# Attention scores from packed halves of q and k in two fp32r passes, with a new order of steps

**Profile.** The page is one execution under the profiler, slowest core; times in us unless marked ns, Lnnn a source line. Parts: engine busy times, 40 slices in busy tenths (PEclk is TensorE's granted clock), DMA queues, the critical chain, the costliest instruction groups (busy, mean ns, idle before and its releaser), DMA issues.

```text
span 222.5 us, 4280 instructions
## 1 busy us (share of the span) xinstructions
PE 192.8 (87%) x1700; PEld 151.9 (68%) x1700; DVE 133.6 (60%) x264; ACT 98.8 (44%) x141; POOL 110.3 (50%) x113
## 2 busy tenths in 40 slices
PE   5857999799989989998997957897979989997990
PEld 2654597565876659696896515675768878786980
DVE  0332630577733195077451498778996999869742
ACT  3231015813378636581636302566365366283321
POOL 8100000526026265462158451494949754988981
PEclk9996569999999999999999996999999999999797
DMA  5962205850506000000200500000000000000021
GB/s 183 304 125 49 49 0 174 326 75 0 194 0 100 1 3 3 5 6 0 74 0 0 191 0 0 0 0 0 4 0 0 3 23 1 0 27 0 25 72 47
DMA packets 4851, 11.47 MB, mean 52 GB/s; under 512 B 672, under 2 KB 3168, under 8 KB 4192
## 3 DMA queue, kind: packets, MB, share of 16 engines
q1 hardware_dynamic: 4832, 11.21, 17.9%
HBM read 8.00 MB, written 1.05 MB: 41 GB/s over the span
## 4 chain that ended last, share of the span: by engine, by line
PE 51%; DVE 24%; ACT 6%; POOL 6%; issue 6%; DMA 5%; SPq 2%; POOLq 0%; DVEq 0%; ACTq 0%
PE banks L1024 5%; PE banks L903 5%; PE banks L973 5%; PE banks L905 5%; PE banks L904 5%; PE banks L1002 4%; DVE n L840 3%; DMA qk_x<-nmT 3%; PE banks L979 3%; DVE vr L859 3%; DVE stats L754 3%; PE banks L1040 2%; PE banks L937 2%; DVE nm L733 2%; PE banks L1193 2%
## 5 line engine op out<-in xcount | busy, mean ns | idle before, releaser
L624 POOL TENSOR_SCALAR_AFFINE_SELECT probs<-probs 128x512 f32<-128x512 f32 (+1 forms) x24 | 18.8, 792 | 56.6 <-ACT probs L482 56.6
L733 DVE TENSOR_REDUCE nm<-banks 128x4 f32<-128x1024 f32 (+1 forms) x24 | 28.0, 1218 | 29.6 <-PE banks L979 29.6
L482 ACT ACTIVATE probs<-banks 128x1024 f32<-128x1024 f32 x24 | 23.0, 1025 | 8.5 <-PE banks L1002 8.5
L676 POOL TENSOR_TENSOR vc<-vc,route 128x1024 f32<-128x1024 f32 x8 | 18.9, 2368 | 9.2 <-DVE route L853 9.2
L635 POOL TENSOR_TENSOR rstd<-var_eps,neg_half 128x2 f32<-128x2 f32 (+2 forms) x18 | 13.2, 733 | 18.9 <-DVE var_eps L761 18.8
L973 PE MATMUL banks<-qk_x 16*128 16x128 f32 (+1 forms) x256 | 16.6, 391 | 3.0 <-DMA qk_x<-qk_sb 2.0
L686 POOL TENSOR_TENSOR zT_l<-where,vT_l 128x1024 fp32r<-128x1024 bf16 x8 | 17.2, 2155 | 2.8 <-issue 2.8
L1189 PE MATMUL banks<-eb_h,zT_h 128*128 128x256 f32 x64 | 17.4, 306 | 0.2 <-DVE zT_h L875 0.2
L973 PEld LDWEIGHTS banks<-qk_x 16*128 16x128 f32 x256 | 11.9, 218 | 7.6 <-issue 2.5
L1190 PE MATMUL banks<-eb_l,zT_h 128*128 128x256 f32 x64 | 16.8, 296 | 0.0
L1002 PE MATMUL banks<-qk_x 17*128 17x256 f32 (+1 forms) x256 | 13.7, 340 | 2.7 <-DVE nm L733 1.2
(11 more groups left out here) (152 smaller groups left out, 505.1 us busy)
## 6 DMA issues: line engine op xcount, KB each, us to landing
qk_x<-qk_sb SPq DMA_DIRECT2D x16, 128.0 KB, 4.2
w_raw<-w_dram SPq DMA_DIRECT2D x1, 1152.0 KB, 5.7
probs<-xT_dram SPq DMA_DIRECT2D x4, 256.0 KB, 4.1
gb<-cT_dram SPq DMA_DIRECT2D x1, 1024.0 KB, 7.5
resid<-x_dram SPq DMA_DIRECT2D x1, 1024.0 KB, 10.0
w_raw<-aT_dram SPq DMA_DIRECT2D x1, 1024.0 KB, 4.9
w_raw<-bT_dram SPq DMA_DIRECT2D x1, 1024.0 KB, 4.9
out_dram<-res SPq DMA_DIRECT2D x8, 128.0 KB, 1.9
```

Of the source, the lines that this page charges most:

```text
L482: act.activation(probs[:, g, :], wide("t", b, g)[:], ACT.Exp, scale=HD ** -0.5).then_inc(exped, 1)
L624: pool.affine_select(out=v, in_=v, pattern=[[0, 4 if g < 4 else 8], [1, P]], compare_op=ALU.is_ge, fill=0.0, base=0, channel_multiplier=-1 ...
L676: pool.tensor_tensor(v, v, route[u % TILE_BUFS][:].unsqueeze(1).broadcast_to([P, RANK, EXP]), ALU.mult)\
L733: dve.tensor_reduce(dst, v, AX.X, ALU.max, negate=True).then_inc(maxed, 1)
```

**Timings so far.**

- time, median of 2 runs: 221.83 us (220.94 to 222.72)
- the profiled execution: 224.9 us, its span 222.5 us
- busy, share of the span: TensorE 87%, its weight loads 68%, VectorE 60%, GpSimd 50%, ScalarE 44%
- chain that ended last: TensorE 51%, VectorE 24%, ScalarE 6%, GpSimd 6%, DMA 5%
- mean granted TensorE clock: 0.947 of full speed

**Computes.**

```python
scores = einsum('bhqd,bhkd->bhqk', q, k) / sqrt(16)      # 16 heads, d = 16, 256 x 256, causal
probs = softmax(where(causal, scores, min))
attn = einsum('bhqk,bhkd->bhqd', probs, v)
x = layernorm(x + attn @ w_o.T)
...
x = layernorm(x + retention(x, ctx));  x = layernorm(x + experts(x))
```

**Change tried.** Batch 0 keeps its float32 score products, but two of its four stacking transfers are issued by ScalarE. For batches 1 to 3, ScalarE rounds q and k to float32r (`qk_hk`), VectorE makes the low halves, and ScalarE copies high halves beside them. Operand `qk_a` holds 32 rows a head: (q high, k high) and under it (q low, k high); `qk_b` holds (q high, k low), with the maximum as two rows, high and low, below it. Each float32 score product becomes two float32r products. A batch is stacked by twelve transfers in place of four, and its maxima by four in place of two. Beyond that: the first weights are loaded through ScalarE's queue; twelve opening matmuls on zeros in place of eight, which wait only for a memset of VectorE; the last expert weights get a buffer of their own, so that their load waits for the attention and no longer for the split of the first; and the whole ORDER is new.

```diff
--- before.py
+++ after.py
-WARM = 8
+WARM = 12
...
-    "ws:0 lc ws:1 qk:0 stack:0 xs:1 xs:2 ws:2 qk:1 s:0:0 s:0:1 stack:1 s:0:2 qk:2 mt:0 v:0 v:1 lr stack:2 t:0:0 "
-    "s:1:0 xs:3 le t:0:1 t:0:2 s:1:1 s:1:2 ot:0 mt:1 s:2:0 ws:3 s:2:1 o:0 xk:0 s:2:2 at:0 qk:3 t:1:0 pow:n1:0 wo:0 "
-    "n1:0 t:1:1 t:1:2 v:2 norm:n1:0 stack:3 xt:0 mt:2 xk:1 ot:1 t:2:0 s:3:0 s:3:1 ab:0 t:2:1 o:1 s:3:2 t:2:2 at:1 "
-    "xq:0 mt:3 gate:0 v:3 ot:2 t:3:0 t:3:1 o:2 pow:n1:1 wo:1 n1:1 at:2 norm:n1:1 t:3:2 sx:0 wo:2 xt:1 ot:3 xv:0 n1:2 "
-    "pow:n1:2 o:3 xq:1 norm:n1:2 at:3 gate:1 xt:2 wo:3 n1:3 sx:1 xv:1 pow:n1:3 gate:2 norm:n1:3 xq:2 xt:3 sx:2 ab:1 "
-    "xq:3 sx:3 ra:0 gate:3 ox:0 ra:1 gs:0 ox:1 gm:0 pow:gs:0 ld ga:0 gs:1 ab:2 gm:1 yt:0 w2:0 yt:1 n2:0 w2:1 "
-    "pow:gs:1 lb norm:n2:0 pow:n2:0 yt:2 yt:3 ga:1 n2:1 x2t:0 w2:2 pow:n2:1 n2:2 ab:3 norm:n2:1 ve:0 ve:1 pow:n2:2 "
-    "norm:n2:2 rt:0 w2:3 db:0 pick:0 route:0 route:1 sum:0 x2t:1 vt:0 ex:0 n2:3 pick:1 rt:1 db:1 z:0 x2t:2 sum:1 "
-    "route:2 pick:2 ve:2 ex:1 z:1 d:0 vt:1 rt:2 ve:3 sum:2 route:3 ex:2 d:1 pow:n2:3 db:2 pick:3 n3:0 n3:1 vt:2 rt:3 "
-    "norm:n2:3 pow:n3:0 z:2 sum:3 pick:4 route:4 n3:2 db:3 ve:4 ex:3 d:2 z:3 sum:4 vt:3 route:5 norm:n3:0 pow:n3:1 "
-    "pick:5 rt:4 pow:n3:2 ve:5 db:4 db:5 vt:4 pow:n3:3 z:4 x2t:3 n3:3 ex:4 sum:5 d:3 rt:5 ex:5 ve:6 route:6 pick:6 "
-    "norm:n3:1 pick:7 z:5 route:7 vt:5 pow:n3:4 ve:7 db:6 db:7 sum:6 rt:6 n3:4 d:4 rt:7 ex:6 vt:6 d:5 norm:n3:2 "
-    "sum:7 z:6 vt:7 pow:n3:5 n3:5 norm:n3:3 z:7 ex:7 pow:n3:6 norm:n3:4 d:6 n3:6 norm:n3:5 pow:n3:7 norm:n3:6 "
-    "norm:n3:7 d:7 n3:7 "
+    "ws:0 stack:0 stack:1 ws:1 xs:1 qk:0 xs:2 lr ws:2 qk:1 v:0 s:0:0 s:0:1 v:1 s:0:2 xs:3 mt:0 qk:2 t:0:0 t:0:1 lc "
+    "t:0:2 ws:3 s:1:0 s:1:1 stack:2 ot:0 s:1:2 o:0 mt:1 qk:3 s:2:0 t:1:0 at:0 s:2:1 t:1:1 wo:0 t:1:2 pow:n1:0 "
...
-        qk_sb = sb("qk_sb", [P, 4, S], F32, att)
-        qk_x = [sb(f"qk_x{i}", [P, 8, S], F32, att) for i in range(2)]
+        qk_hk, qk_hl, qk_lk = (sb(n, [P, 4, S], F32R, att) for n in ("qk_hk", "qk_hl", "qk_lk"))
+        qk_a = [sb(f"qk_a{i}", [P, 8, S], F32R, att) for i in range(2)]
+        qk_b = [sb(f"qk_b{i}", [P, 8, S], F32R, att) for i in range(2)]
...
-        ea, eb = (w_raw[:, 0:2048].rearrange("p (k n) -> p k n", k=KD) for _ in range(2))
+        ea, eb = w_raw[:, 0:2048].rearrange("p (k n) -> p k n", k=KD), eb_raw
...
+        def stacked_by(b):
+
+            return (64 if b % 2 == 0 else 192) + 192 * (b // 2)
+
+        def nm_stacked_by(b):
+            return (32 if b % 2 == 0 else 64) + 64 * (b // 2)
...
-            for n in range(3):
+            for n in range(1, 3):
                 load_w(n)
             for b in range(1, B):
                 load_x(b)
 
             def stack_scores(b):
 
-                sp.wait_ge(qk_copied, b + 1)
-                if b < 2:
+                sp.wait_ge(qk_hi, b + 1)
+                if b < 3:
                     sp.wait_ge(ones_ready, b + 1)
-                else:
+                if b >= 2:
                     sp.wait_ge(full["t"], SG * (b - 1))
-                for r in range(4):
-                    rows = slice(HEAD_ROWS * r, HEAD_ROWS * r + HD)
-                    sp.dma_start(flat(qk_x[b % 2][rows]), flat(qk_sb[HEAD_ROWS * r:HEAD_ROWS * (r + 1)]))\
-                      .then_inc(stacked[b % 2], 16)
+
+                def move(dst, row, src):
+                    for r in range(2 if b == 0 else 4):
+                        rows = slice(HEAD_ROWS * r + row, HEAD_ROWS * r + row + HD)
+                        sp.dma_start(flat(dst[rows]).bitcast(F32), flat(src[HEAD_ROWS * r:HEAD_ROWS * (r + 1)]).bitcast(F32))\
+                          .then_inc(stacked[b % 2], 16)
+
+                move(qk_a[b % 2], 0, qk_hk)
+                if b >= 1:
+                    sp.wait_ge(qk_dup, 2 * b)
+                    sp.wait_ge(qk_lo, 2 * b)
+                    move(qk_a[b % 2], HD, qk_lk)
+                    move(qk_b[b % 2], 0, qk_hl)
 
             def stack_max(b):
                 sp.wait_ge(nmT_copied, b + 1)
+                if b >= 1:
+                    sp.wait_ge(nm_lo, b)
                 if b >= 2:
                     sp.wait_ge(full["t"], SG * (b - 1))
-                for h in range(2):
-                    sp.dma_start(pairs(qk_x[b % 2][HD::HEAD_ROWS])[:, h, 0], nmT[8 * h:8 * h + 8])\
-                      .then_inc(nm_stacked[b % 2], 16)
+                to = ((qk_a[0], HD, nmT_h),) if b == 0 else ((qk_b[b % 2], HD, nmT_h), (qk_b[b % 2], HD + 1, nmT_l))
+                for dst, row, src in to:
+                    for h in range(2):
+                        sp.dma_start(pairs(dst[row::HEAD_ROWS])[:, h, 0].bitcast(F32), src[8 * h:8 * h + 8].bitcast(F32))\
+                          .then_inc(nm_stacked[b % 2], 16)
...
-                sp.wait_ge(ab_lo, 2)
-                sp.dma_start(flat(eb), bT).then_inc(ld_b, 16)
+                sp.wait_ge(full["o"], QT * B)
+                sp.dma_start(flat(eb[:]), bT).then_inc(ld_b, 16)
...
+            a, b = W_CHUNKS[0]
+            act.dma_start(w_raw[:, a:b], w[:, a:b]).then_inc(ld_w[0], 16)
...
             def qk(b):
                 act.wait_ge(full["qk"], b + 1)
-                if b >= 1:
-                    act.wait_ge(stacked[(b - 1) % 2], 64 * ((b - 1) // 2 + 1))
-                act.activation(qk_sb[:], wide("qk", b)[:].rearrange("p (m s) -> p m s", m=4), ACT.Copy)\
-                   .then_inc(qk_copied, 1)
+                src = wide("qk", b)[:].rearrange("p (m s) -> p m s", m=4)
+                if b == 0:
+                    act.activation(qk_hk[:].bitcast(F32), src, ACT.Copy).then_inc(qk_hi, 1)
+                    act.wait_ge(qk_hi, 1)
+                    act.wait_ge(ones_ready, 1)
+                    for r in range(2, 4):
+                        act.dma_start(flat(qk_a[0][HEAD_ROWS * r:HEAD_ROWS * r + HD]).bitcast(F32),
+                                      flat(qk_hk[HEAD_ROWS * r:HEAD_ROWS * (r + 1)]).bitcast(F32)).then_inc(stacked[0], 16)
+                    return
+                act.wait_ge(stacked[(b - 1) % 2], stacked_by(b - 1))
+                act.activation(qk_hk[:], src, ACT.Copy).then_inc(qk_hi, 1)
+                act.wait_ge(qk_hi, b + 1)
+                act.activation(qk_hl[:, 0:2], qk_hk[:, 0:2].bitcast(F32), ACT.Copy).then_inc(qk_dup, 1)
+                act.activation(qk_lk[:, 2:4], qk_hk[:, 2:4].bitcast(F32), ACT.Copy).then_inc(qk_dup, 1)
...
+            dve.memset(warm[:], 0.0).then_inc(warm_ready, 1)
...
+            def qk(b):
+                if b == 0:
+                    return
+                dve.wait_ge(qk_hi, b + 1)
+                src = wide("qk", b)[:].rearrange("p (m s) -> p m s", m=4)
+                low(qk_hl[:, 2:4], src[:, 2:4], qk_hk[:, 2:4], qk_lo)
+                low(qk_lk[:, 0:2], src[:, 0:2], qk_hk[:, 0:2], qk_lo)
+
+            def mt(b):
+                if b == 0:
+                    return
+                dve.wait_ge(nmT_copied, b + 1)
+                low(nmT_l[:], narrow("mt", b)[0:NH, 0:S], nmT_h[:], nm_lo)
...
+                    pe.wait_ge(warm_ready, 1)
+                    for _ in range(WARM):
+                        pe.matmul(wide("qk", 0)[:, 0:512], warm[:], warm[:].unsqueeze(1).broadcast_to([P, 4, P]),
+                                  start=True, stop=True)
                     pe.wait_ge(pool_const, 6)
-                    for _ in range(WARM):
-                        pe.matmul(wide("qk", 0)[:, 0:512], ident_bf[:], causal[:].unsqueeze(1).broadcast_to([P, 4, P]),
-                                  start=True, stop=True)
...
+            def operands(b, rows):
+
+                def at(v, n, real=False):
+                    def group(r):
+                        g = v[HEAD_ROWS * r:HEAD_ROWS * r + n]
+                        return g.bitcast(F32) if real else g
+                    return group
+
+                if b == 0:
+                    return [(at(qk_a[0], rows if rows == HD else HR, True), True)]
+                return [(at(qk_a[b % 2], HEAD_ROWS), False), (at(qk_b[b % 2], rows), True)]
+
             def s(b, p):
 
                 for g in (2 * p, 2 * p + 1):
                     take("s", b, g)
                 if p == 0:
-                    pe.wait_ge(stacked[b % 2], 64 * (b // 2 + 1))
+                    pe.wait_ge(stacked[b % 2], stacked_by(b))
                 t, keys, heads = (0, P, range(4)) if p == 0 else (1, S, range(2 * p - 2, 2 * p))
-                x = qk_x[b % 2]
                 for n, m in enumerate(heads):
-                    for r in range(4):
-                        rows = slice(HEAD_ROWS * r, HEAD_ROWS * r + HD)
-                        c = 512 * (r % 2) + keys * n
-                        pe.matmul(wide("s", b, 2 * p + r // 2)[:, c:c + keys], x[rows, q_of(m), t * P:(t + 1) * P],
-                                  x[rows, k_of(m), 0:keys], start=n == 0, stop=False)
+                    for x, last in operands(b, HD):
+                        for r in range(4):
```

(63 more changed lines are left out.)

**Outcome.** The changed kernel takes 244.58 us, median of 11 runs (242.88 to 246.22), against 223.59 us, median of 10 runs of the kernel before (220.94 to 226.47). The difference is 21 us, where a gain to 214 us was forecast. The profiled execution has a span of 242.5 us.

What follows compares the result with a forecast made beforehand. TensorE was taken as the attention's limit. From 221.8 us, 4 off for score products, 4 for the start, 1 for order and expert weights, and 1 added for extra work and transfers gave 213.8; predicted 214 us, 80% range 206 to 222.

Steps and rivals of the forecast that it cites:

- Eight more transfers: Packing: added subtractions, copies and eight transfers, each near 4.2 us to land, mostly have room; batch 1 loses 1 us.
- the strongest way to a loss: Batch 1's packed operands land late, TensorE idles some 6 us, clock falls: 226 us; slower by over 2% put at 0.08.
- The new order: Whole list of steps: the new order and the earlier expert weights together gain 1 us.
- Half the time for float32r over 256 columns: Attention score products: each float32r product takes half the time, unchanged over 128 columns; saves 7 us of TensorE, 4 counted.
- The start: Stacking of batch 0: two queues, earlier first load and v:0 in the wait bring 2 us, a better clock 2 more.
- Behind the attention: After the attention: no term of its own; the earlier expert weights share the 1 us gain with the new order.

**Why the prediction was wrong.**

**Main cause.** Two costs add up to the 21 us: the transfers that the packing needs, and the new order of steps. Stacking a batch takes twelve transfers in place of four. Without the eight added ones the changed kernel took 235.0 us in place of 244.6, so they cost 9.6 us there. With the old order of steps as well it took 227.9 us, so the new order costs 7.1 us more. The end of the attention says the same: it comes at 121.5 us before and 138.1 us after the change, at 128.6 us without the eight transfers, and at 121.1 us with the old order too. The last 4 us, from 227.9 to 223.6 us, lie behind the attention, where that old order has a loss of its own: one of its steps had to be moved beside work of VectorE that it slows down. In the old order the transfers cost far more: eight of them added to the kernel before, with the waits for them and nothing else, took it from 222.8 to 258.7 us (ratio 1.1714, interval 1.1633 to 1.1796), and taken out of the packed kernel they gave back 25.3 us (253.2 to 227.9 us).

**Eight more transfers were put at 1 us lost, since most has room.** This is the step that failed. It read the median time to landing of one transfer, 4.2 us, and not what twelve in a row do: one queue issues them in 7.5 us, 0.6 us each, and the last group lands 8.2 us later. The 8 KB of maxima stand behind them, and ScalarE may not overwrite their source buffers until they have been read. In the changed kernel TensorE stood 7.7 us for the maxima of batch 0, with the large loads between the twelve transfers and them, and then ran at half clock (0.50) until 52.7 us. The forecast did name operands that land late, an idle TensorE and a lower clock as the strongest way to a loss, at 226 us; it expected them of the packed operands of batch 1, and the maxima behind them were what came late. Where the transfers alone were added to the kernel before, TensorE's busy time up to the end of the attention rose from 108.2 to 128.6 us for the same products, and its idle time from 13.3 to 26.5 us.

**The new order was put at 1 us gained, without a reason.** This step failed too: it costs. With the old arithmetic it ended the attention 12.7 us later. With the packed arithmetic it is two things at once. It moves the maxima ahead of the copy that has to wait for transfers, and saves 8.6 us against the old order (253.2 to 244.6 us); with the eight transfers gone the same list is 7.1 us slower than the old one (235.0 against 227.9 us). A part of what it costs comes from the large loads, which it issues ahead of the maxima of batch 0: with the loads behind them and all transfers kept, the changed kernel took 237.6 us. Another part was taken to be that TensorE stands 5.9 us for VectorE's row maxima, since each batch's maxima are turned right behind its last scores. Giving TensorE other work there took those waits away and made the changed kernel 5 us slower (249.6 us). The opposite edit, this early turning put into the kernel before, made it slower as well: its quickest execution took 231.6 us against 220.7 us. The two fit together if standing for VectorE costs where nobody waits for the transfers of the maxima (1.1 us in the kernel before), and a later sending costs where TensorE does wait for them (7.7 us and more in the packed kernel); that is argued from the waits and not tested. With the loads moved, the eight transfers gone and other work in those places, all at once, 232.4 us are left, 4.5 us above the 227.9 us of the old order. What makes these stays open.

**Half the time for float32r over 256 columns, 7 us of TensorE saved, 4 us on the path.** The direction holds, the size was off. A float32 score product is one pair of records, and the packing makes it two float32r products. At full clock a group of four heads' products over 256 columns takes near 0.80 us for its 16 records and took 1.15; over 128 columns 31 records take 1.12 us and 32 took 1.10, unchanged as estimated. That is 0.35 us four times a batch, 4.2 us in three batches in place of 7. None of it reached the end: without the eight added transfers and in the old order the packed attention ended at 121.1 us against 121.5 us.

**The start, 2 us by two queues and earlier work and 2 us by the clock.** TensorE's first score product began at 16.3 us in place of 17.8, so 1.5 us were won. The forecast took the 4.37 us in which the last stacking transfer lands as TensorE's wait; TensorE worked in more than half of it and stood 2.0 us before the change and 2.4 us after it. From the end of ScalarE's copy the four transfers of batch 0 took 5.98 us on two queues (10.21 to 16.19) against 6.38 us on one (11.39 to 17.77): 0.4 us. The Trainium skill, page "DMA: Bandwidth & Descriptors", section "Issuing engines are not separate DMA queues", says that transfers started by several engines run on the same DMA engines and that this saves only the issuing time. The trace agrees: the last transfer was issued 1.3 us sooner behind the copy and took 0.9 us longer to land. The clock gave nothing in the end. It did fall later, as the forecast said: it was 0.50 from 25.4 to 32.2 us, where it had been 0.50 from 17.9 to 31.6 us. But TensorE then stood from 31.9 to 39.6 us for the maxima, and the clock was 0.50 again from 35.6 to 52.7 us, where the kernel before had full clock.

**Behind the attention.** It was taken as part of the 1 us gained; it lost 3.4 us. In the chain of the changed kernel the split of the last expert weights holds GpSimd for 4.65 us at 156 us, ahead of the normalisation that VectorE's routing waits for. VectorE's instructions also became longer there. The eight that make the operand `zT_h` of the expert products took 1.99 us each on average in place of 1.34, and VectorE was busy 84.9 us in place of 78.7. All six kernels with the new list show 1.99 us, the float32 one too, and all five with the list before 1.33 to 1.42 us, so this comes with the order of steps and not with the packing. No run changed this part of the list alone, so its share in the 3.4 us is open.

**What to carry to other kernels.**

When a faster product needs its operands laid out anew, cost the layout first: issue time of one transfer times their number, the landing of the last with all in flight, and what stands behind them in the queue. Add the transfers alone to the old kernel and time it before writing the arithmetic: that one run took 36 us more here, for products that could save 4 us. Time a new order of steps by itself as well. It fits one set of durations: the same list helped the kernel with twelve transfers a batch by 8.6 us and cost the one with four 7.1 us.

**What was not expected of the hardware.**

- Transfers between rows of on-chip memory keep the DMA engines busy and move little: a busy share of 0.97 at 120 GB/s from 17 to 31 us, against 0.95 at 353 GB/s from 31 to 40 us, when the large loads ran. Why is open.
- Two float32r products over 128 columns take as long as the one float32 product that they replace (1.12 against 1.10 us for a group), and over 256 columns 0.70 of it (0.80 against 1.15 us).
- What transfers cost TensorE is split differently from kernel to kernel. Added to the kernel before, they brought 20 us of longer busy time at a lower clock beside 13 us of idle time; taken out of the packed kernel in the same order of steps, they gave back 7 us of busy time and 21 us of idle time.
- VectorE's product of two operands in on-chip memory took 0.56 us in the kernel before and 2.35 us where an instruction of GpSimd on such operands ran at the same time.
